# Loads behind the first head transfers, and six weight products split in three passes, in a retention and mixture-of-experts kernel

## The chip, the cores and the metric

The kernel runs on the eight cores of one Trainium2 chip. Every core runs the same program on its own inputs, with no traffic between cores. The metric is the device time of the slowest core in microseconds (us). PE is TensorE, ACT ScalarE, DVE VectorE, POOL GpSimd, and SP is the engine that issues most DMAs.

## The reference, cut to what matters

The input `x` holds 2048 tokens of 128 features. It is normalised to `xn`, and the result is `x` + two-layer retention of `xn` + mixture of experts of `xn`:

```python
for i in range(2):                       # retention, 16 heads of 8, decay D
    ln_x = layer_norm(x, ln1_g[i], ln1_b[i])
    q, k, v, xo = split(ln_x @ proj_w[i] + proj_b[i])
    ret = ((q @ k.T) * D) @ v            # causal, per head
    x = x + (ret * silu(xo)) @ reto_w[i] + reto_b[i]
    h = layer_norm(x, ln2_g[i], ln2_b[i])
    x = x + gelu(h @ ffn1_w[i] + ffn1_b[i]) @ ffn2_w[i] + ffn2_b[i]
# mixture of experts, 8 experts, top 2, and a shared one:
h = silu(xf @ w1[e].T + b1[e]) * (xf @ w3[e].T + b3[e])
y = y + cw[:, e:e + 1] * (h @ w2[e].T + b2[e])
```

All is in float32.

## The kernel before, in words

Each core owns 256 tokens. Since the retention state depends on all earlier tokens, it computes layer 0 for all 2048 tokens, in four macro tiles of 512 tokens which are numbered 0, 1, 3, 2 in the order of work; macro 3 holds the core's own tokens in its second half. Layer 1 is computed for the own 256 tokens, and for the others only as far as keys and values, which go into one state. The experts and the shared expert are ten units (`up` and `down` steps) on the own tokens. Rows are kept transposed: 128 features on the partitions and tokens in the free direction. So a weight product is one matmul of a 128x128 weight by 128x512 rows in layer 0, and by 128x256 in layer 1.

The work is cut in steps, such as `q.3.0` (queries of macro 3, layer 0), and the order of the steps on each engine is written out in five texts, `PE`, `ACT_STEPS`, `DVE`, `POOL` and `SP`. Each engine goes through its text from first to last and cannot pass a step whose wait is not over. The digits behind a slash in `PE` are the PSUM banks of a step; a step waits until the reader of the step before in that bank is done (`wait_free`). There are seven such banks, and one for the retention.

What a macro goes through at entry: `stats` (DVE, waits for the load of the macro), `var` (POOL, two power operations), `norm` (DVE), `spread` (four transposes on PE, then ACT applies gain and offset and writes `rows_n`, a ring of three), then the products `q`, `k`, `x`, `v`. ACT takes q, k and x out of PSUM, and DVE takes v. SP then copies q and v within SBUF into the places of their heads (`q_heads`, line 469, four DMAs; `v_turned`, line 478, two DMAs). `score` (PE, 64 small matmuls in four banks) needs the head transfer of q; DVE masks three banks, ACT and POOL the fourth; `pv` follows. `base` and `centre` make the transposed residual `xT`. `centre_w`, `fold_ffn`, `fold_rows` and `gain_w` prepare weights. After `reto` the squares are summed (`turn_r`) and a `spread` of kind 2 (kind 3 in layer 1) is written by DVE, for the four `ffn1` products.

SP first issues loads without a wait: half of x.0, weights 0.0 (q, x, k, v of layer 0, 256 KB), x.1, x.3, x.2, the decays, weights 0.1 (576 KB: reto, ffn2, ffn1), unit 0, the third small table (508 KB), weights 1.0, unit 1, weights 1.1 and unit 2. ACT issues the other half of x.0, two small tables, the own tokens and b2. Then SP goes through its text. The two products that the change rewrites are line 1034 (q, k, x) and line 1157 (ffn1), each one float32 matmul.

## Time and profile before

| What | Value |
|---|---|
| median of three runs | 161.69 us (160.11 to 162.13) |
| the profiled execution | 159.58 us |
| its span on the slowest core, core 4 | 157.5 us (the cores: 154.5 to 157.5) |
| PE busy | 148.0 us, 94% of the span |
| DVE, ACT, POOL busy | 88.2, 82.4, 48.7 us |
| HBM read | 7.93 MB |

The span runs from the first to the last instruction of a core; the time of the execution holds 2.1 us more. PE is the busiest engine, but its records overlap and the clock is not the same in all of them, so the chain of waits and the stretches below say more than the share.

### The profile page before, as it was taken

Reading aid. Unit: us, or ns where it says so; the run is one execution under the profiler, and the core shown is the slowest. Engines: PE = TensorE matmul, PEld = TensorE weight load, DVE = VectorE, ACT = ScalarE, POOL = GpSimd, SP = SyncE. Lnnn points to the kernel's source line nnn. Section 1 sums busy time; section 2 is a strip of 40 time slices with the busy share of each in tenths; the row PEclk is TensorE's granted clock in tenths of the full one; section 3 lists DMA queues with packets and bytes.
Section 4 is the critical chain, followed back from the end, with each engine's and each line's share of the span. In section 5 each row is a group of like instructions: output and inputs, shape, how many; then the busy total and the mean of one; then the engine's idle time right before and its main releaser. Section 6 shows DMA issues by size and latency. Waiting matters only on the chain.

```text
span 157.5 us, 5661 instructions; the slowest of 8 cores (154.5 to 157.5 us)
## 1 busy us (share of the span) xinstructions
PE 148.0 (94%) x2340; PEld 103.4 (66%) x2340; DVE 88.2 (56%) x237; ACT 82.4 (52%) x189; POOL 48.7 (31%) x66
## 2 busy tenths in 40 slices
PE   6998917999999999999999999999999999999993
PEld 2355605777748777665845596754568878889892
DVE  1679933448694647674754371531257568462473
ACT  1964651639644698608455465254234832259450
POOL 8659830211244430026000351152045712020020
PEclk9999995579999999999999999999999999999998
DMA  5899971201110010300000030300001003321501
GB/s 111 188 291 317 305 242 66 58 28 58 35 40 4 17 54 4 67 4 4 4 6 0 6 99 5 100 0 4 2 0 37 27 11 100 104 93 29 179 0 33
DMA packets 5672, 10.77 MB, mean 68 GB/s; under 512 B 904, under 2 KB 2192, under 8 KB 5648
## 3 DMA queue, kind: packets, MB, share of 16 engines
q1 hardware_dynamic: 4912, 9.76, 21.5%
q10 hardware_dynamic: 736, 0.66, 1.9%
q8 instruction: 18, 0.29, 0.8%
q14 instruction: 6, 0.05, 0.1%
HBM read 7.93 MB, written 0.13 MB: 51 GB/s over the span
## 4 chain that ended last, share of the span: by engine, by line
PE 89%; DMA 6%; SPq 1%; DVE 1%; ACT 1%; issue 1%
PE banks L1193 11%; PE banks L1157 10%; PE banks L1165 10%; PE banks L1104 8%; PE banks L1034 7%; PE banks L986 6%; PE banks L1125 6%; DMA q_heads<-qT 6%; PE banks L1203 6%; PE banks L1051 5%; PE banks L1139 3%; PE banks L1211 3%; PE banks L1149 3%; PE banks L1025 2%; PE banks L1090 2%; PE banks L1001 1%
## 5 line engine op out<-in xcount | busy, mean ns | idle before, releaser
L870 DVE TENSOR_TENSOR scores<-banks,decays_s 128x512 f32<-128x512 f32 x27 | 17.0, 684 | 7.8 <-PE banks L1104 7.8
L1193 PE MATMUL banks<-xT,unit_s 128*128 128x256 f32 x80 | 19.8, 382 | 0.0
L545 POOL TENSOR_TENSOR scores<-scores,decays_s 128x512 f32<-128x512 f32 x9 | 11.5, 1274 | 24.7 <-ACT scores L577 24.7
L1165 PE MATMUL banks<-gelus,layer_s 128*128 128x512 f32 (+1 forms) x40 | 18.7, 556 | 0.0
L1157 PE MATMUL banks<-rows_n,layer_s 128*128 128x512 f32 (+1 forms) x40 | 17.5, 564 | 0.0
L577 ACT ACTIVATE gelus<-banks,biases 128x512 f32<-128x512 f32 (+1 forms) x20 | 12.3, 644 | 9.8 <-PE banks L1157 9.6
L679 ACT ACTIVATE silus<-banks,small 128x256 f32<-128x256 f32 x20 | 9.5, 473 | 14.2 <-PE banks L1193 13.0
L1104 PE MATMUL banks<-q_heads,kT 32*64 32x128 f32 x576 | 12.6, 310 | 4.4 <-DMA q_heads<-qT 4.4
L1193 PEld LDWEIGHTS banks<-xT,unit_s 128*128 128x128 f32 x80 | 14.6, 190 | 2.2 <-issue 0.5
L577 ACT ACTIVATE scores<-banks 128x512 f32<-128x512 f32 x9 | 5.4, 598 | 19.2 <-PE banks L1104 19.2
L1034 PE MATMUL banks<-rows_n,layer_s 128*128 128x512 f32 (+1 forms) x30 | 15.1, 604 | 0.0
L1104 PEld LDWEIGHTS banks<-q_heads,kT 32*64 32x64 f32 x576 | 10.1, 149 | 6.6 <-issue 6.1
L614 ACT ACTIVATE banks<-banks 128x128 f32<-128x128 f32 x34 | 9.0, 264 | 10.1 <-PE banks L1211 10.1
L526 POOL TENSOR_SCALAR var_eps<-square_sums 128x4 f32<-128x4 f32 (+1 forms) x10 | 1.9, 194 | 39.0 <-ACT banks L614 28.3
L935 DVE SCALAR_TENSOR_TENSOR hidden<-banks,small,silus 128x256 f32<-128x256 f32 x20 | 9.6, 479 | 5.9 <-ACT silus L679 5.8
L539 POOL TENSOR_TENSOR q_decayed<-qT,small 128x512 f32<-128x512 f32 (+1 forms) x5 | 5.8, 1160 | 18.4 <-PE banks L1139 15.8
L986 PE MATMUL banks<-zeros 128*128 128x512 f32 x16 | 10.0, 775 | 1.4 <-DVE zeros L965 1.4
L1203 PE MATMUL banks<-unit_s,hidden 128*128 128x128 f32 x80 | 10.8, 278 | 0.3 <-DVE hidden L935 0.3
L1125 PEld LDWEIGHTS banks<-scores,v_heads 128*32 128x32 f32 x576 | 8.5, 110 | 4.0 <-issue 4.0
L1203 PEld LDWEIGHTS banks<-unit_s,hidden 128*128 128x128 f32 x80 | 10.2, 192 | 1.3 <-issue 0.9
L557 POOL TENSOR_TENSOR k_group<-kv_tok,small 128x256 f32<-128x256 f32 x8 | 5.8, 726 | 15.9 <-DVE kv_tok L906 15.5
L1157 PEld LDWEIGHTS banks<-rows_n,layer_s 128*128 128x128 f32 x40 | 7.0, 190 | 5.1 <-issue 4.6
(133 smaller groups left out, 260.2 us busy)
## 6 DMA issues: line engine op xcount, KB each, us to landing
unit_s<-in_units SPq DMA_DIRECT2D x10, 384.0 KB, 3.3
layer_s<-in_layer_w SPq DMA_DIRECT2D x2, 576.0 KB, 13.1
q_heads<-qT SPq DMA_DIRECT2D x16, 64.0 KB, 2.4
v_turned<-v_tok SPq DMA_DIRECT2D x8, 128.0 KB, 2.5
res<-in_x SPq DMA_DIRECT2D x3, 256.0 KB, 8.8
layer_s<-in_layer_w SPq DMA_DIRECT2D x2, 256.0 KB, 9.3
small<-in_small SPq DMA_DIRECT2D x1, 508.0 KB, 12.8
decays_s<-in_decays SPq DMA_DIRECT2D x1, 256.0 KB, 9.9
```

The costliest lines, as they stand in the source:

```text
L545: pool.tensor_tensor(mine, mine, over(decays_s[:, QUADS - 1], 2 * SIDES), ALU.mult).then_inc(masked.sem, 1)
L577: return act.activation(to, source, func, **more).then_inc(made.done[made.bank(step, j)], 1)
L870: taken(step, r, dve.tensor_tensor(scores[:, score_slot(step), r], p, over(decays_s[:, r], 2 * SIDES), ALU.mult))
L935: taken(step, 0, dve.scalar_tensor_tensor(out=hidden[:, u % 2, k, :], in0=bank(step)[:, OWN:2 * OWN], scalar=col("b3")[:, b:b + 1], in1=si ...
L986: done(pe.matmul(ret[:], zeros[:, 0:P], zeros[:], start=True, stop=True))
L1034: done(pe.matmul(to[:, c], weight(kind, l), normed(("spread", t, w))[:, c], start=True, stop=True))
L1104: ins = pe.matmul(to, kT[quad(r), n, at], q_heads[quad(r), n, half * PAIR:(half + 1) * PAIR, at], start=True, stop=True, skip_group_check= ...
L1125: ins = pe.matmul(ret[quad(r), tokens(2 * g + i, a)], v_heads[:, n, a, 2 * g + i, r, j * QP:(j + 1) * QP], scores[:, slot, r, i * SIDES + ...
L1157: done(pe.matmul(to[:, c], weight("ffn1", l, f), normed(("spread", t, w))[:, c], start=True, stop=True))
L1165: done(pe.matmul(to, weight("ffn2", l, f), gelus[:, n, f, c], start=(f == 0), stop=(f == FFN - 1)))
L1193: ins = pe.matmul(to[:, n * OWN:(n + 1) * OWN], unit_s[:, u % UP_RING, a:a + P], xnT, start=True, stop=True)
L1203: ins = pe.matmul(tile_of(to, i if u < UNITS - 1 else 0), tile_of(hidden[:, u % 2, k], i), unit_s[:, u % UP_RING, (4 + k) * P:(5 + k) * P] ...
```

## The change

Three edits. First, on SP the load of x.2 comes behind the decays, and the large loads stand in the `SP` text as steps of their own: unit 0 and weights 0.1 behind the head transfers of macro 0, and the others among those of macros 1, 3 and 2. Second, each q, k, gate (`x`) and ffn1 product becomes three float32r matmuls into the same bank: high weights by high rows, low weights by high rows, high weights by low rows. ACT writes the high parts by a copy into a float32r tile, POOL the low parts by a subtraction: four times for weights (`w_hi`, `w_lo`; 384 or 512 columns) and eight times more for rows (the copy behind each entry `spread` is in that step; `hi` and `lo` for the others). v, reto, ffn2, keys and values of layer 1 and the units stay float32. Third, the orders and banks of all engines are written anew, and there are six warm-up matmuls at the start for eight.

```diff
 F32 = mybir.dt.float32
+F32R = mybir.dt.float32r
 ALU = mybir.AluOpType
 ACT = mybir.ActivationFunctionType
 AX_X = mybir.AxisListType.X
...
+SPLIT = (3 + FFN) * P
 
...
 PE = """
-    warm.0 warm.1 warm.2 warm.3 cbias/0 warm.4 spread.0.0/1 warm.5 warm.99 warm.6 q.0.0/2 k.0.0/3 centre.0/4 v.0.0/5
-    spread.1.0/6 turn_k.0.0/0 x.0.0/1 spread.3.0/2 q.1.0/3 v.1.0/4 score.0.0.0/6502 q.3.0/1 spread.2.0/3 fold_ffn.0/2
-    fold_rows.1/6 score.0.0.1/5103 pv.0.0.0 k.3.0/4 k.1.0/2 pv.0.0.1 kv.0.0/65 v.3.0/3 turn_k.1.0/1 x.1.0/0 inter.0.0
-    score.1.0.0/2561 reto.0.0/4 x.3.0/0 score.1.0.1/3125 k.2.0/6 pv.1.0.0 turn_r.0.2/0 turn_k.3.0/4 pv.1.0.1
-    score.3.0.0/5361 q.2.0/2 spread.0.2/0 centre.1/4 centre.3/1 score.3.0.1/5326 ffn1.0.0.0/4 up.1.0/0 up.0.0/1 up.1.1/5
-    up.0.1/6 kv.1.0/32 turn_k.2.0/4 v.2.0/1 ffn1.0.0.2/6 ffn1.0.0.3/4 ffn2.0.0.0/0 ffn1.0.0.1/1 inter.1.0 kv.2.0/56
-    ffn2.0.0.1 reto.1.0/2 pv.3.0.0 score.2.0.0/3415 turn_r.1.2/6 pv.3.0.1 x.2.0/2 ffn2.0.0.2 kv.3.0/35 spread.1.2/4
...
+    warm.0 warm.1 warm.2 warm.3 cbias/0 warm.98 spread.0.0/1 warm.99 v.0.0/2 q.0.0/3 x.0.0/4 k.0.0/5 spread.1.0/6
+    turn_k.0.0/1 spread.3.0/2 kv.0.0/30 spread.2.0/5 v.3.0/1 score.0.0.0/4203 q.3.0/6 v.1.0/1 q.1.0/5 x.1.0/4 k.1.0/2
+    centre.0/0 score.0.0.1/6154 q.2.0/2 turn_k.1.0/6 k.3.0/0 fold_ffn.0/1 kv.1.0/56 v.2.0/0 turn_k.3.0/1 centre.3/3 pv.0.0.0
+    score.1.0.0/2564 centre.2/0 up.0.1/1 pv.0.0.1 centre.1/3 inter.0.0 score.1.0.1/2560 k.2.0/4 pv.1.0.0 reto.0.0/3
+    turn_k.2.0/1 pv.1.0.1 kv.2.0/20 x.3.0/5 inter.1.0 kv.3.0/64 turn_r.0.2/1 fold.1/3 fold_rows.1/5 reto.1.0/0 x.2.0/2
+    score.3.0.0/4613 spread.0.2/5 turn_r.1.2/0 up.1.0/2 up.0.0/3 pv.3.0.0 score.3.0.1/4610 spread.1.2/5 up.1.1/3
+    ffn1.0.0.1/2 ffn1.0.0.0/0 pv.3.0.1 ffn1.0.0.2/4 inter.3.0 ffn1.0.0.3/6 ffn2.0.0.0/1 reto.3.0/5 ffn1.1.0.2/3 ffn2.0.0.1
+    turn_r.3.2/2 ffn2.0.0.2 score.2.0.0/4065 ffn2.0.0.3 ffn1.1.0.0/3 spread.3.2/2 ffn1.1.0.1/4 pv.2.0.0 score.2.0.1/5063
+    turn_r.0.1/1 ffn2.1.0.0/2 ffn1.3.0.0/4 ffn1.3.0.2/3 pv.2.0.1 ffn1.3.0.1/5 ffn2.3.0.0/0 inter.2.0 ffn2.3.0.1 ffn1.3.0.3/1
...
+    spread.3.3/6 down.5/2 down.6/5 ffn1.3.1.2/4 ffn1.3.1.1/0 ffn1.3.1.3/1 ffn1.3.1.0/6 up.7.0/3 up.7.1/2 ffn2.3.1.0/5
+    up.8.1/4 ffn2.3.1.1 up.8.0/6 ffn2.3.1.2 ffn2.3.1.3 down.7/0 up.9.1/1 turn_r.3.4/3 up.9.0/2 down.8/6 down.9/5 last/4
...
 ACT_STEPS = """
-    fill.4 fill.5 base.0 spread.0.0 q.0.0 k.0.0 centre.0 spread.1.0 v.0.0 spread.3.0 x.0.0 q.1.0 score.0.0.0 q.3.0
-    spread.2.0 gain_w v.1.0 score.0.0.1 base.2 base.3 k.1.0 base.1 k.3.0 x.1.0 v.3.0 score.1.0.0 x.3.0 score.1.0.1 k.2.0
-    turn_r.0.2 score.3.0.0 q.2.0 centre.1 centre.3 score.3.0.1 ffn1.0.0.0 up.0.0 up.0.1 up.1.0 up.1.1 ffn1.0.0.2 ffn1.0.0.3
...
+    fill.4 fill.5 w_hi.0.0 spread.0.0 q.0.0 v.0.0 k.0.0 x.0.0 spread.3.0 spread.1.0 spread.2.0 base.0 q.3.0 q.1.0 x.1.0
+    k.1.0 v.1.0 centre.0 base.3 k.3.0 score.0.0.0 q.2.0 w_hi.0.1 score.0.0.1 base.2 centre.3 base.1 centre.2 score.1.0.0
+    v.3.0 centre.1 up.0.1 gain_w w_hi.1.0 score.1.0.1 w_hi.1.1 k.2.0 v.2.0 x.3.0 turn_r.0.2 x.2.0 score.3.0.0 turn_r.1.2
+    up.0.0 hi.0.2 up.1.0 score.3.0.1 up.1.1 ffn1.0.0.1 hi.1.2 ffn1.0.0.2 ffn1.0.0.0 ffn1.0.0.3 ffn1.1.0.2 turn_r.3.2
+    score.2.0.0 ffn1.1.0.0 ffn1.1.0.1 hi.3.2 score.2.0.1 turn_r.0.1 ffn1.3.0.0 ffn1.3.0.2 ffn1.3.0.1 ffn1.3.0.3 turn_r.2.2
...
 DVE = """
-    stats.0 norm.0 cbias shift.0 stats.1 stats.3 stats.2 norm.1 norm.3 v.0.0 turn_k.0.0 centre_w.0 norm.2 v_turn.0.0
-    score.0.0.0 v.1.0 fold_ffn.0 fold_rows.1 shift.3 shift.2 score.0.0.1 shift.1 centre_w.1 v_turn.1.0 kv.0.0 turn_k.1.0
-    v.3.0 gated.0.0 score.1.0.0 reto.0.0 v_turn.3.0 score.1.0.1 turn_k.3.0 score.3.0.0 spread.0.2 score.3.0.1 up.0.0 up.0.1
...
+    stats.0 norm.0 stats.2 stats.1 stats.3 v.0.0 shift.0 norm.1 shift.1 cbias norm.3 shift.3 turn_k.0.0 norm.2 kv.0.0
+    v_turn.0.0 v.3.0 shift.2 score.0.0.0 v.1.0 centre_w.0 score.0.0.1 turn_k.1.0 v_turn.1.0 fold_ffn.0 kv.1.0 v.2.0
+    turn_k.3.0 score.1.0.0 v_turn.3.0 gated.0.0 up.0.1 score.1.0.1 centre_w.1 turn_k.2.0 reto.0.0 v_turn.2.0 kv.2.0
+    gated.1.0 kv.3.0 fold.1 fold_rows.1 reto.1.0 score.3.0.0 spread.0.2 up.0.0 up.1.0 score.3.0.1 spread.1.2 up.1.1
...
 POOL = """
-    fill.1 fill.0 fill.2 fill.3 var.0 tables var.1 var.3 q.0.0 var.2 x_bias q.1.0 score.0.0.0 score.0.0.1 q.3.0 score.1.0.0
-    score.1.0.1 turn_r.0.2 score.3.0.0 score.3.0.1 q.2.0 score.2.0.0 turn_r.1.2 turn_r.3.2 score.2.0.1 turn_r.0.1 kvtok.0.1
...
+    fill.0 fill.2 fill.1 fill.3 var.0 w_lo.0.0 tables lo.0.0 var.1 var.3 var.2 q.0.0 lo.3.0 lo.1.0 lo.2.0 q.1.0 score.0.0.0
+    w_lo.0.1 score.0.0.1 score.1.0.0 q.3.0 x_bias score.1.0.1 w_lo.1.0 w_lo.1.1 q.2.0 turn_r.0.2 score.3.0.0 turn_r.1.2
+    lo.0.2 score.3.0.1 lo.1.2 turn_r.3.2 score.2.0.0 lo.3.2 score.2.0.1 turn_r.0.1 kvtok.0.1 turn_r.2.2 kvtok.0.0 turn_r.3.1
...
 SP = """
-    q.0.0 v.0.0 q.1.0 v.1.0 q.3.0 v.3.0 q.2.0 v.2.0 down.0 down.1 v.3.1 q.3.1 down.2 down.3 down.4 down.5 down.6
+    load.x.2 v.0.0 q.0.0 load.unit.0 load.weights.0.1 v.3.0 v.1.0 q.1.0 q.3.0 load.unit.1 load.unit.2 v.2.0 load.small.2
+    load.weights.1.0 load.weights.1.1 q.2.0 v.3.1 q.3.1 down.0 down.1 down.2 down.3 down.4 down.5 down.6
 """
 
         square_sums = sb("square_sums", [P, MACROS, 5, NT])
         kv_w = sb("kv_w", [P, 2 * P])
         rows_n = sb("rows_n", [P, N_RING, MT])
+        rows_hi = sb("rows_hi", [P, N_RING, MT], F32R)
+        rows_lo = sb("rows_lo", [P, N_RING, MT], F32R)
+        layer_hi = sb("layer_hi", [P, LAYERS, SPLIT], F32R)
+        layer_lo = sb("layer_lo", [P, LAYERS, SPLIT], F32R)
         var_eps = sb("var_eps", [P, MACROS, 5, 2, NT])
         rstd = sb("rstd", [P, MACROS, 5, 2, NT])
         zeros = sb("zeros", [P, MT])
@@ -371,6 +378,10 @@
         normed_ready = Count(sem("entry_normed"), "dve", {"norm": 1})
         shift_ready = Count(sem("base_shift_ready"), "dve", {"shift": 1})
         based_ready = Count(sem("entry_based"), "act", {"base": 1})
+        weights_hi = Count(sem("weights_hi_ready"), "act", {"w_hi": 1})
+        weights_lo = Count(sem("weights_lo_ready"), "pool", {"w_lo": 1})
+        rows_hi_ready = Count(sem("rows_hi_ready"), "act", {"hi": 1, **{("spread", t, 0): 1 for t in range(MACROS)}})
+        rows_lo_ready = Count(sem("rows_lo_ready"), "pool", {"lo": 1})
         eps_added = Count(sem("eps_added"), "pool", {"turn_r": 1})
         kv_w_ready = Count(sem("kv_weights_ready"), "act", {"gain_w": 1})
         rstd_ready = Count(sem("rstd_ready"), "pool", {"var": 2, "turn_r": 1})
@@ -399,10 +410,18 @@
         def base_of(t, l):
             return xT[:, t] if l == 0 else res[:, t]
 
+        def ring_slot(step):
+
+            return [s for s in ORDER_OF["pe"] if s[0] == "spread"].index(step) % N_RING
+
         def normed(step):
-
-            own = [s for s in ORDER_OF["pe"] if s[0] == "spread"]
-            return rows_n[:, own.index(step) % N_RING]
+            return rows_n[:, ring_slot(step)]
+
+        def split_cols(part):
+
+            a = where_w[("q", "ffn1")[part]][0]
+            width = (3, FFN)[part] * P
+            return slice(a, a + width), slice(part * 3 * P, part * 3 * P + width)
 
         def wait_ring(eng, step):
             last = before("pe", step, N_RING, ("spread",))
@@ -444,16 +463,18 @@
             load_weights(0, 0)
             load_x(1)
             load_x(LAST)
-            load_x(2)
             sp.dma_start(decays_s[:], decays.rearrange("p (r n) -> p r n", r=QUADS)).then_inc(s_decays, 16)
-            load_weights(0, 1)
-            load_unit(0)
-            sp.dma_start(small_s[2][:], small_3).then_inc(s_small[2], 16)
-            load_weights(1, 0)
-            load_unit(1)
-            load_weights(1, 1)
-            load_unit(2)
             for step in ORDER_OF["sp"]:
+                if step[0] == "load":
+                    kind, n = step[1], step[2:]
+                    if kind == "x":
+                        load_x(*n)
+                    elif kind == "weights":
+                        load_weights(*n)
+                    elif kind == "unit":
+                        load_unit(*n)
+                    elif kind == "small":
+                        sp.dma_start(small_s[2][:], small_3).then_inc(s_small[2], 16)
                 if step[0] == "q":
                     t, l = step[1:]
                     n, c = seq(t, l) % 2, cols_of(l)
@@ -555,6 +576,16 @@
                     own = (t, g) == (LAST, 1)
                     decay = over(col("decay_k"), 2) if own else col("decay_k_group").rearrange("p (i n) -> p i n", n=P)
                     pool.tensor_tensor(k_group[:, n, i], kv_tok[:, n, i, 0:P], decay, ALU.mult).then_inc(k_group_ready.sem, 1)
+                elif kind == "w_lo":
+                    l, part = step[1:]
+                    a, b = split_cols(part)
+                    pool.wait_ge(weights_hi.sem, weights_hi.at(("w_hi", l, part)))
+                    pool.tensor_tensor(layer_lo[:, l, b], layer_s[:, l, a], layer_hi[:, l, b].bitcast(F32), ALU.subtract).then_inc(weights_lo.sem, 1)
+                elif kind == "lo":
+                    t, w = step[1:]
+                    c, slot = norm_cols(w), ring_slot(("spread", t, w))
+                    pool.wait_ge(rows_hi_ready.sem, rows_hi_ready.at(("spread" if w == 0 else "hi", t, w)))
+                    pool.tensor_tensor(rows_lo[:, slot, c], rows_n[:, slot, c], rows_hi[:, slot, c].bitcast(F32), ALU.subtract).then_inc(rows_lo_ready.sem, 1)
                 elif kind == "x_bias":
                     pool.wait_ge(s_small[2], 16)
                     pool.tensor_tensor(out_bias[:], col("lnf_b"), col("sb2"), ALU.add).then_inc(s_bias_sum.sem, 1)
@@ -606,6 +637,18 @@
                     wait_made(act, step)
                     act.wait_ge(s_small[0], 16)
                     take(step, 0, normed(step), bank(step), ACT.Identity, scale=col("ln1_g", 0), bias=col("ln1_b", 0))
+                    made.wait_taken(act, step)
+                    act.activation(rows_hi[:, ring_slot(step)], normed(step), ACT.Copy).then_inc(rows_hi_ready.sem, 1)
+                elif kind == "hi":
+                    t, w = step[1:]
+                    c, slot = norm_cols(w), ring_slot(("spread", t, w))
+                    made.wait_taken(act, ("spread", t, w))
+                    act.activation(rows_hi[:, slot, c], rows_n[:, slot, c], ACT.Copy).then_inc(rows_hi_ready.sem, 1)
+                elif kind == "w_hi":
+                    l, part = step[1:]
+                    a, b = split_cols(part)
+                    act.wait_ge(s_w[l][part], 16)
+                    act.activation(layer_hi[:, l, b], layer_s[:, l, a], ACT.Copy).then_inc(weights_hi.sem, 1)
                 elif kind == "turn_r":
                     t, w = step[1:]
                     wait_made(act, step)
@@ -978,6 +1021,16 @@
             def wait_rows(t, w):
                 made.wait_taken(pe, ("spread", t, w))
 
+            def split_product(to, l, at, t, w, c):
+
+                slot = ring_slot(("spread", t, w))
+                hi, lo = [parts[:, l, at:at + P] for parts in (layer_hi, layer_lo)]
+                pe.wait_ge(weights_lo.sem, weights_lo.at(("w_lo", l, 0 if at < 3 * P else 1)))
+                pe.wait_ge(rows_lo_ready.sem, rows_lo_ready.at(("lo", t, w)))
+                pe.matmul(to, hi, rows_hi[:, slot, c], start=True, stop=False)
+                pe.matmul(to, lo, rows_hi[:, slot, c], start=False, stop=False)
+                return pe.matmul(to, hi, rows_lo[:, slot, c], start=False, stop=True)
+
             def step_of(step):
                 kind = step[0]
                 if kind == "warm":
@@ -1028,10 +1081,7 @@
                     t, l = step[1:]
                     c, w = cols_of(l), 0 if l == 0 else 1
                     to = product(step)
-                    if seq(t, l) in (0, MACROS):
-                        pe.wait_ge(s_w[l][0], 16)
-                    wait_rows(t, w)
-                    done(pe.matmul(to[:, c], weight(kind, l), normed(("spread", t, w))[:, c], start=True, stop=True))
+                    done(split_product(to[:, c], l, where_w[kind][0], t, w, c))
                 elif kind == "v":
                     t, l = step[1:]
                     to = product(step)
@@ -1151,10 +1201,7 @@
                     t, l, f = step[1:]
                     c, w = cols_of(l), 2 if l == 0 else 3
                     to = product(step)
-                    if seq(t, l) in (0, MACROS):
-                        pe.wait_ge(s_w[l][1], 16)
-                    wait_rows(t, w)
-                    done(pe.matmul(to[:, c], weight("ffn1", l, f), normed(("spread", t, w))[:, c], start=True, stop=True))
+                    done(split_product(to[:, c], l, (3 + f) * P, t, w, c))
                 elif kind == "ffn2":
                     t, l, f = step[1:]
                     c, n = cols_of(l), seq(t, l) % 2
```

## Rows read from the trace of the kernel before

**Rows 1.** Cores: span from first to last instruction, granted clock of TensorE.
```profile
core 4: 157.5 us, clock 0.965
core 6: 154.8 us, clock 0.989
```
**Rows 2.** The chain of waits in order of time: start, length, what.
```profile
11.99 0.87 PE banks L1034 x2
...
15.53 8.97 DMA q_heads<-qT
24.63 2.01 PE banks L1104 x64
...
42.17 1.14 PE banks L1104 x63
...
49.47 1.03 PE banks L1125 x64
...
59.72 0.69 PE banks L1090 x48
...
60.99 0.89 PE banks L1042 x8
...
82.53 0.86 PE banks L1165 x2
...
151.18 1.74 PE banks L1193 x8
152.94 0.48 ACT silus L679
```
**Rows 3.** The page's groups: busy, mean ns of one, idle before and releaser.
```profile
L1104 PE MATMUL banks<-q_heads,kT 32*64 32x128 f32 x576 | 12.6, 310 | 4.4 <-DMA q_heads<-qT 4.4
```
**Rows 4.** Stretches of core 4: length, busy time by engine, granted clock, DMA share, GB/s.
```profile
15.50:24.60 9.10, 4.14 (x24) 2.95 (x24) 5.49 (x13) 4.94 (x7) 4.87 (x6) 0.94 0.85 263
24.60:34.00 9.40, 9.37 (x151) 6.98 (x155) 3.79 (x10) 3.17 (x6) 1.27 (x1) 0.51 0.16 38
...
126.00:157.50 31.50, 28.91 (x370) 24.77 (x368) 17.57 (x47) 12.90 (x31) 3.54 (x6) 0.99 0.23 69
```
**Rows 5.** Groups of instructions on PE's weight load, ACT and POOL.
```profile
L1157 PEld LDWEIGHTS banks<-rows_n,layer_s 128*128 128x128 f32 x40 | 7.0, 190 | 5.1 <-issue 4.6
...
L577 ACT ACTIVATE scores<-banks 128x512 f32<-128x512 f32 x9 | 5.4, 598 | 19.2 <-PE banks L1104 19.2
L602 ACT ACTIVATE res<-res,base_shift,rstd 128x128 f32<-128x128 f32 x16 | 6.5, 482 | 0.1
L577 ACT ACT_TABLE_LOAD x8 | 10.3, 1283 | 0.1
...
L545 POOL TENSOR_TENSOR scores<-scores,decays_s 128x512 f32<-128x512 f32 x9 | 11.5, 1274 | 24.7 <-ACT scores L577 24.7
```
**Rows 6.** DVE in order of time, 8 to 22 us: start, length, instruction.
```profile
12.42 0.86 DVE L765 BATCH_NORM_STATS2 stats<-res 128x6 f32<-128x128 f32 x4
...
13.92 3.14 DVE L785 TENSOR_SCALAR norm_tok<-res,mean_var,rstd 128x128 f32<-128x128 f32 x8
...
16.98 0.68 DVE L806 TENSOR_TENSOR v_tok<-banks,small 128x512 f32<-128x512 f32 x1
...
19.92 1.10 DVE L785 TENSOR_SCALAR norm_tok<-res,mean_var,rstd 128x128 f32<-128x128 f32 x4
```
**Rows 7.** SP's issues in order of time: start, length, instruction.
```profile
13.66 2.46 SPq L469 DMA_DIRECT2D q_heads<-qT  x4
17.68 1.14 SPq L478 DMA_DIRECT2D v_turned<-v_tok  x2
```
**Rows 8.** DMA issues of the page: count, KB each, median us from issue to landing.
```profile
q_heads<-qT SPq DMA_DIRECT2D x16, 64.0 KB, 2.4
...
decays_s<-in_decays SPq DMA_DIRECT2D x1, 256.0 KB, 9.9
```

40 lines of the change are left out of this document (16 added, 24 removed).

## The prediction

> **What bounds the kernel now.** I read the cores first: core 4 sets the time and a core with a higher mean clock is 2.7 us shorter [rows 1]. Then the chain of waits: apart from one DMA and a few last steps it is PE throughout, piece behind piece, from 24.63 us to 152.94 us [rows 2]. So from 24.63 us a microsecond less of PE work is a microsecond gained, as long as nothing new makes PE wait. Ahead of that stands the one large hole: the chain goes from the first q product (11.99 us) by the head transfer (8.97 us, where the same transfer takes 2.4 us in the median [rows 8]) to the first score, and PE sits idle for 4.4 us [rows 3]. Third, the stretches: PE is busy 4.14 of the 9.10 us up to 24.6, and in the next 9.40 us the granted clock is 0.51, so PE ran at 1.2 GHz for nearly all of it, behind the idle time [rows 4]. The same score piece costs 2.01 us there and 1.14 later [rows 2]. From 126 us to the end PE is idle for only 2.6 of 31.5 us [rows 4].
>
> **The passes, on PE.** A float32 product of 512 columns leaves two records and takes 0.86 us (L1165 x2 [rows 2]), 0.43 per record; one of 256 columns takes 0.87 for four records (L1193 x8 [rows 2]), 0.43 per product. No row shows a float32r pass. From above: a pass costs as much as a half product, 0.43 us for 512 columns. From below: records of 128 columns follow each other at 0.11 us (L1042 x8, 0.89 us [rows 2]), and no weight load and matmul of this trace go faster with a full array, so 0.11. I take a pass as half a record, 0.216 us, since one rounded operand has no low part to go through; this lies between the ends and not near either. The weight load ahead of each pass (190 ns each, overlapped [rows 5]; it follows at 0.11 in L1042) hides under 0.216, and just under 0.108 for 256 columns. The Trainium skill, page FP8 and Floating Point Precision, section TensorE Precision Notes, gives true float32 four passes and a reduced reading one, which makes 0.215 us of the 0.86. With my value three passes are 0.65 us, 0.21 less than now; with the ends they are 0.33 or 1.30 us. There are 12 + 16 such products of 512 columns and 3 + 4 of 256 (0.11 less each): 5.9 + 0.8 = 6.7 us less PE work.
>
> **The splits, beside PE.** ACT gets twelve copies (0.60 us for 512 columns, as its copy of scores [rows 5]), some 6.5 us, and POOL twelve subtractions at up to 1.27 us [rows 5], some 14 us. Fewer changes between Silu and Gelu in its order save ACT about four table loads of 1.28 us [rows 5]. On average both have room. What counts is delay: between `spread` and its product there are now 0.6 + 1.27 us more. In layer 0 from the second macro on and in layer 1 other PE steps lie between (`down.5 down.6`, 1.8 us, in front of the last ffn1), and I charge 1.5 us for what isn't covered. At the start nothing covers them. DVE suffers beside POOL: eight norms take 3.14 us while POOL works, 0.39 each, and four take 1.10 us with POOL idle, 0.28 each [rows 6]. So a DVE step next to a subtraction loses about 0.1 us, in the 1.5 us above.
>
> **The loads, and what they bring.** The decays' DMA, issued at the place that x.2 now has, landed 9.9 us after its issue [rows 8], which is at about 12.9 us; the large loads are behind it in the same queue and did not hold it up much, so x.2 lands now at 12.5 to 12.9. Taken alone, the head transfer of macro 0 shrinks from 8.97 us to about 4.2 (2.46 us for four issues [rows 7], and 2.4 from the last one, less its own 0.6). But DVE's order puts `stats.2` first, ahead of `stats.1`, `stats.3` and `v.0.0`, and DVE passes nothing. Before, `stats.2` was the last of the three, starting at 12.42 and over by 13.92 [rows 6], the others done while the loads came in. Now three of 1.5 us begin at 12.7: 17.2, then `v.0.0` until 17.9, where before it ended at 17.66 [rows 6]. SP has `v.0.0` (1.14 us) ahead of `q.0.0`, and it too waits: q's four DMAs are issued from 19.0 instead of 13.66 [rows 7] and land at about 23.3. ACT has `v.0.0` ahead of `k.0.0`, so `turn_k` waits as well. PE is done with v, q, gate and k of macro 0 at about 14.5 (split included), and `spread.1.0` needs a norm that ends at 19.2: idle for 4.7 us, about the same as now, and with the same result, some 9 us at 1.2 GHz. Then come, partly at that clock, three spreads, `turn_k`, `kv`, `v.3.0`, each behind its norm: the first score begins at about 26, 1.4 us later than now.
>
> **From there to `pv.1.0.1`.** After it ACT is the bound: its order from `base.0` (27.5) to `score.1.0.1` has four bases of 1.6 us (four of 0.48, overlapping [rows 5]), 20 copies of 0.5 to 0.7 and two v spreads of 0.8, 19 us in a row, and banks and `pv` wait for it. This gives 47 for `score.1.0.1`, 1.3 for POOL's mask, and `pv.1.0.1` over at 49.5, where it is over at 50.5 now (49.47 + 1.03 [rows 2]). More work is behind PE then. Done earlier are `q.2.0` 0.86, `v.2.0` 0.89, three centres and `turn_k.2.0` at 0.44, `up.0.1` 0.87 and `kv.1.0` 0.69 [rows 2]: 5.1 us of today's remaining work; still to do are `x.3.0` 0.65, a `turn_r` and `fold_rows` (0.5 each): 1.6. The larger loads now land among this: unit 0 and weights 0.1 at 27, needed at 31; the small table at about 45, needed by ACT at 45.5 (`up.0.1`), weights 1.0 and 1.1 at 46 and 48, needed at 46 and 47.5. No cover is left there, and 1 us is charged. If they came 3 us later, ACT and behind it DVE would wait that long.
>
> **The sum.** The end of PE's work now: 152.94. Position at `pv.1.0.1`: -1.0. Work moved: -5.1 + 1.6 = -3.5. Passes still to come: 16 ffn1 and `x.2.0` at 0.21, and 0.8 in layer 1: -4.4. Uncovered splits +1.5, late loads +1.0. Together -6.4 us, so the profiled execution of 159.58 us becomes 153.2. It stands 1.3% below the median of the runs, 161.69; in their terms 155.2. Its runs lie up to 1.6 us apart from each other, and I say **155.0 us**.
>
> **Forecast (0.48).** As summed, own range 151 to 159: the pass at 0.216, the start no earlier, gain from passes and from work put into the start.
>
> **Rival A, the start does come early (0.24).** x.2 lands by 10.5, or DVE's order costs less than I read. Then heads go out at 15 to 16, PE is idle for about 1 us where it was idle for 4.4, and the score starts at 19 to 20, with the clock at 2.4 GHz as before the hole. For it: the stretch up to 24.6 has a DMA share of 0.85 [rows 4], and nothing stands behind x.2 now. Against it: the queue gives x.2 the decays' place. It gives 5 us of start and 4 us of clock (9.4 us at 0.51 against 5), less what ACT's queue takes back, 2: 155 - 7 = 148 us.
>
> **Rival B, the splits and loads starve PE (0.16).** Place: rows_lo ahead of q.3.0 and q.1.0, then the small table ahead of `up.0.1`. The Trainium skill, page SBUF — State Buffer, section SBUF: two separate sides, calls the ports that DVE and GpSimd share an exclusive lock, so a DVE step with two inputs in SBUF would wait out a whole subtraction. The eight norms in 3.14 us speak against a full wait, 0.1 us each [rows 6]. Four whole waits of 1.27 us in the chain to the first score are 5 us: 160 us, and with loads 2 us late 162. No difference by the measurement.
>
> **Rival C, slower: a float32r pass costs a half product (0.12).** Place: every pass. At 0.43 us three passes are 1.30 for 0.86; against my sum each product of 512 columns costs 0.65 more and of 256 columns 0.32: 28 x 0.65 + 7 x 0.32 = 20 us, of which ACT's bound start hides about 4. 155 + 16 = 171 us. It decides from 0.29 us per pass, at which the passes give nothing back; between 0.29 and 0.43 the kernel turns slower. Nothing in the trace excludes it; the weight load's own 190 ns [rows 5] would, if it did not overlap, be 0.41 a pass and come to the same.
>
> **The numbers.** 2% of 161.69 is 3.2 us, about what a measurement of this kernel can tell from no change: faster is below 158.5, slower above 164.9. Faster: A 0.24 and the forecast's 0.46: 0.70. Within 2%: B 0.14, the forecast's tail 0.02, C with a middling pass price 0.02: 0.18. Slower: C 0.10 and B 0.02: 0.12. The range 146 to 163 leaves out C and the tails of A and B, together under 0.2.
>
> **What would show it.** In the changed profile: records of 512 columns that follow at 0.216 on the new line (at 0.43: C). A first stats of macro 2 that waits for a DMA until 12.5 us, a head DMA issued at about 19, PE idle for more than 4 us ahead of the second spread, and a granted clock near 0.5 behind it (none of these: A). ACT without idle time between 28 and 47. PE's last product at about 146.5. Idle PE ahead of q.3.0 or DVE waiting for POOL points to B. The forecast is wrong if the first score starts below 22 or the pass is dearer than 0.25.

## The result, and the profile after

The changed kernel takes **162.35 us** (median of 20 runs, 160.07 to 166.04); the kernel before, run beside it on the same chip, 160.55 us (159.24 to 162.57). The ratio is **1.0093, interval 1.0055 to 1.0131**. The time lies inside the predicted range, but on the other side of the kernel before: 155.0 us and a gain of 4% were forecast, and the change costs 0.9%.

The profiled execution took 162.89 us. Its cores (span, granted clock) lie far apart, and from about 147 us on all eight ran at a granted clock of 0.81, which cost them 0.7 to 1.8 us and which no core of the kernel before shows; this state comes and goes from execution to execution and is not put down to the change. Where sizes matter I use medians over the eight cores.

```profile
core 3: 161.1 us, clock 0.951
core 4: 154.4 us, clock 0.981
```

**What came out as forecast: the start.** The vector engine (DVE) in order of time on core 3, start and length first, against [rows 6]:

```profile
11.39 0.87 DVE L808 BATCH_NORM_STATS2 stats<-res 128x6 f32<-128x128 f32 x4 [3.98 <-DMA res<-in_x]
...
15.79 0.68 DVE L849 TENSOR_TENSOR v_tok<-banks,small 128x512 f32<-128x512 f32 x1
...
20.15 3.11 DVE L828 TENSOR_SCALAR norm_tok<-res,mean_var,rstd 128x128 f32<-128x128 f32 x4
```

`stats.2` waits for x.2 (until 11.39, forecast 12.5 to 12.9), `v.0.0` stands behind three sets of statistics, and the head DMA of macro 0 is issued at 17.77 instead of 13.66 [rows 7]. The four norms of the last row take 3.11 us, where four took 1.10 [rows 6]. The first score starts at 24.7 us in the median of the cores, where it was 23.9.

**What did not: 38 to 57 us.** PE on core 3 in order of time; in brackets the idle time ahead of a piece and what the profile takes to have ended it:

```profile
40.31 0.94 PE L1154 MATMUL banks<-q_heads,kT 32*64 32x128 f32 x43 [0.15 <-issue]
...
46.54 0.50 PE L1030 MATMUL banks<-rows_hi,layer_hi 128*128 128x512 f32 x1
46.87 0.40 PE L1031 MATMUL banks<-rows_hi,layer_lo 128*128 128x512 f32 x1
47.11 0.39 PE L1032 MATMUL banks<-rows_lo,layer_hi 128*128 128x512 f32 x1
51.27 1.39 PE L1175 MATMUL banks<-scores,v_heads 128*32 128x64 f32 x64 [3.77 <-POOL scores L566]
52.59 2.08 PE L1199 MATMUL banks<-gateT,layer_s 128*128 128x512 f32 x2
...
55.42 1.10 PE L1175 MATMUL banks<-scores,v_heads 128*32 128x64 f32 x64
```

The three passes of a product follow each other at 0.23 us, near the 0.216 I took. Then PE stands still ahead of `pv.1.0.0` for 3.77 us, and behind it one float32 product (two records) takes 2.08 us, where the same product takes 1.12 in e14 at full clock. All eight cores stop at this very instruction, for 1.3 to 3.8 us. The stretches (length; busy time of PE, weight load, DVE, ACT, POOL; granted clock, DMA share, GB/s):

```profile
15.00:25.00 10.00, 5.15 (x88) 4.53 (x88) 9.09 (x28) 7.04 (x11) 9.16 (x9) 0.81 0.52 126
...
28.00:47.00 19.00, 18.85 (x519) 15.87 (x518) 14.58 (x26) 15.04 (x31) 8.77 (x7) 1.00 0.58 161
...
42.00:51.00 9.00, 5.50 (x203) 4.16 (x201) 6.48 (x11) 5.47 (x11) 5.04 (x6) 1.00 0.72 198
51.00:57.00 6.00, 5.73 (x195) 4.06 (x197) 2.09 (x4) 0.41 (x1) 2.70 (x2) 0.72 0.01 3
```

SP's issues in the same trace, in order of time:

```profile
41.35 0.57 SPq L477 DMA_DIRECT2D small<-in_small  x1
41.96 1.55 SPq L457 DMA_DIRECT2D layer_s<-in_layer_w  x2
```

The small table and the weights of layer 1 go out from 41.35; the DMA engines are then 0.72 busy for 9 us, and the stop falls into that. After it the granted clock is 0.72.

**Who is waited for.** The row names POOL's mask of `score.1.0.1`. The kernel's own text speaks against it: `pv.1.0.0` waits for the mask of `score.1.0.0`, which POOL had done at 44.3. On five cores the releaser is "issue", nothing that the profile shows. And the stops have a period. PE pauses after 21 matmuls of `score.1.0.0` (core 3), after 6 of `inter.0.0` (core 1, 1.7 us), ahead of `pv.1.0.0` (all eight), after 55 of `pv.1.0.1` (core 1) and after 50 of `inter.1.0` (five cores, 0.4 to 1.0 us). Between one of these points and the next lie 125 matmuls three times (43 + 4 + 4 + 64 + 4 + 6, then 58 + 64 + 3, then 64 + 2 + 4 + 55) and 126 the fourth time. Each matmul has its weight load, so that is 250 PE instructions and a few waits. The profile's table of queues has an "instruction" queue:

```profile
q8 instruction: 19, 0.31, 0.8%
```

19 packets of 0.31 MB are 16 KB each, and 19 blocks of 256 instructions would hold PE's 4742 (2371 matmuls and as many weight loads). So the reading is: PE's instructions are fetched in blocks by DMA, and a block that comes late leaves PE without instructions. The start of each packet of this queue is in the trace, and it bears this out. Ahead of the stop at `pv.1.0.0` a packet starts 2.0 to 4.3 us after PE has passed the block boundary before it (after 6 of `inter.0.0`), and PE goes on 2.4 to 2.6 us after that start, on all eight cores. On core 3 the packet starts at 48.69 and PE goes on at 51.27. With the loads in front (e1b) the same packet starts 0.4 to 1.0 us after the boundary, and the stop is at most 0.6 us. The Trainium skill, page Runtime: NRT & Kernel Launch, section Instruction fetch mechanics, says that an engine's instructions are refilled in blocks of 16 KiB, 256 instructions, over a DMA queue of its own. The packets and the distance of 125 pairs agree. It also calls the cost of crossing a block "mostly hidden"; here it is not while bulk loads fill the DMA engines, nor in one place without them, as the experiments show.

**Accounts.** Two tables, medians over eight cores. For the first I cut each core's span into stretches of 2 us; "lost to the clock" is busy time times (1 − granted clock), summed; "work" is the rest of the busy time. About 1.0 us of the clock's part in the changed kernel, and 0.7 in e10, is the tail at 0.81. Rows further down are experiments.

| kernel | PE idle | lost to the clock | PE's work |
|---|---|---|---|
| before | 9.2 | 2.2 | 143.8 |
| changed | 14.4 | 5.4 | 138.6 |
| changed, one float32 product (e3) | 14.3 | 3.8 | 144.3 |
| changed, loads in front (e1b) | 13.1 | 4.1 | 138.0 |
| orders alone, loads in front (e10) | 11.6 | 3.2 | 142.9 |
| reordered start (e9b) | 12.8 | 1.7 | 138.8 |
| the same, `v.1.0` sooner (e14) | 11.0 | 0.0 | 139.0 |

| kernel | `pv.1.0.1` over at | PE matmuls up to there | from there to the end |
|---|---|---|---|
| before | 48.2 | 750 | 107.1 |
| orders alone (e10) | 51.1 | 832 | 106.5 |
| loads in front (e1b) | 53.0 | 842 | 102.5 |
| changed | 55.5 | 842 | 102.9 |
| e14 | 47.6 | 842 | 102.1 |

So the passes did take 5 us of work off PE. It came back as 5.2 us of idle time and 3.2 us lost to the clock, nearly all before 66 us or in the tail: from 62 to 122 us PE has no idle time in either kernel.

### The profile page after: what moved, and what is told of

Its sections match the earlier page's. It is cut to its first block, busy times and chain, and to the rows that moved or that the text cites. A ratio compares the mean times of both kernels' runs of the same rounds, so it can differ in the third digit from the quotient of the medians.

```text
span 161.1 us, 5748 instructions; the slowest of 8 cores (154.4 to 161.1 us)
## 1 busy us (share of the span) xinstructions
PE 146.2 (91%) x2371; PEld 109.8 (68%) x2371; DVE 92.1 (57%) x237; ACT 84.7 (53%) x199; POOL 66.2 (41%) x80
## 4 chain that ended last, share of the span: by engine, by line
PE 76%; DMA 9%; DVE 7%; SPq 2%; issue 2%; POOL 1%; ACT 1%; DVEq 0%
PE banks L1240 11%; PE banks L1212 10%; PE banks L1250 6%; PE banks L1154 5%; PE banks L1175 5%; DMA res<-in_x 5%; PE banks L1030 5%; PE banks L1101 5%; PE banks L1031 4%; PE banks L1032 4%; DMA layer_s<-in_layer_w 4%; PE banks L1199 4%; PE banks L1189 3%; PE banks L1258 3%; DVE norm_tok L828 3%; PE banks L1078 3%
## 5 line engine op out<-in xcount | busy, mean ns | idle before, releaser
L1240 PE MATMUL banks<-xT,unit_s 128*128 128x256 f32 x80 | 20.6, 389 | 0.0
L1030 PE MATMUL banks<-rows_hi,layer_hi 128*128 128x512 f32 (+1 forms) x35 | 18.9, 540 | 0.9 <-POOL rows_lo L588 0.9
L1212 PE MATMUL banks<-gelus,layer_s 128*128 128x512 f32 (+1 forms) x40 | 19.4, 571 | 0.0
L588 POOL TENSOR_TENSOR rows_lo<-rows_n,rows_hi 128x512 fp32r<-128x512 f32 (+1 forms) x10 | 11.6, 1160 | 10.6 <-ACT rows_hi L646 8.8
L1240 PEld LDWEIGHTS banks<-xT,unit_s 128*128 128x128 f32 x80 | 14.6, 194 | 1.7
L1175 PE MATMUL banks<-scores,v_heads 128*32 128x64 f32 x576 | 10.2, 224 | 3.8 <-POOL scores L566 3.8
L1031 PE MATMUL banks<-rows_hi,layer_lo 128*128 128x512 f32 (+1 forms) x35 | 13.4, 383 | 0.0
L1032 PE MATMUL banks<-rows_lo,layer_hi 128*128 128x512 f32 (+1 forms) x35 | 13.2, 377 | 0.0
L1154 PE MATMUL banks<-q_heads,kT 32*64 32x128 f32 x576 | 12.0, 295 | 0.2 <-issue 0.2
L949 DVE SCALAR_TENSOR_TENSOR kv_tok<-banks,rstd,bkv_rows 128x256 f32<-128x256 f32 x16 | 7.0, 479 | 7.8 <-PE banks L1101 7.7
L560 POOL TENSOR_TENSOR q_decayed<-qT,small 128x512 f32<-128x512 f32 (+1 forms) x5 | 6.5, 1297 | 11.9 <-PE banks L1189 8.0
```

What stands on the lines that cost most here:

```text
L588: pool.tensor_tensor(rows_lo[:, slot, c], rows_n[:, slot, c], rows_hi[:, slot, c].bitcast(F32), ALU.subtract).then_inc(rows_lo_ready.sem, 1)
L1030: pe.matmul(to, hi, rows_hi[:, slot, c], start=True, stop=False)
L1031: pe.matmul(to, lo, rows_hi[:, slot, c], start=False, stop=False)
L1032: return pe.matmul(to, hi, rows_lo[:, slot, c], start=False, stop=True)
L1154: ins = pe.matmul(to, kT[quad(r), n, at], q_heads[quad(r), n, half * PAIR:(half + 1) * PAIR, at], start=True, stop=True, skip_group_check= ...
L1175: ins = pe.matmul(ret[quad(r), tokens(2 * g + i, a)], v_heads[:, n, a, 2 * g + i, r, j * QP:(j + 1) * QP], scores[:, slot, r, i * SIDES + ...
```

## Experiments

What each computes is the same as in the reference unless said; "ratio" is always to the kernel before, with its 95% interval.

**The loads.** e1: the changed kernel with all eight loads (x.2 and seven large ones) in front of SP's order.

```diff
-    load.x.2 v.0.0 q.0.0 load.unit.0 load.weights.0.1 v.3.0 v.1.0 ... load.small.2
-    load.weights.1.0 load.weights.1.1 q.2.0 ...
+    load.x.2 load.weights.0.1 load.unit.0 load.small.2 load.weights.1.0 load.unit.1
+    load.weights.1.1 load.unit.2 v.0.0 q.0.0 v.3.0 v.1.0 ...
```

> The changed kernel with all loads issued at the start as before (x.2 ahead of them); passes and orders unchanged. Theory L (the third small table and the weights of layer 1, 1.34 MB, issued at 41 us, hold up PE at 45 to 56 us, through ACT's waits for them and through PE's own instruction fetches, which share the DMA engines): the idle time of 2 to 4 us ahead of pv.1.0.0 is gone, and ratio to the kernel before 0.97 to 0.985, although the head transfer of macro 0 is slow again. Theory P (the passes and splits themselves cost what they save): 1.00 to 1.02, and PE is idle at pv.1.0.0 as before.

0.985 (0.975 to 0.995), but from few runs; repeated with more:

> The changed kernel with all loads in front, once more and in more rounds: its first ratio, 0.985, came from few runs. If the move of the loads costs the 2.4% that it gave, the ratio is 0.98 to 0.99 (157 to 158.5 us). The profiled cores speak for less: their median span was 155.7 us with 155.2 before, and the form with loads in two lots came out at 0.9975 with more runs; if they are right, it is 0.99 to 1.00 (158.5 to 160 us), and the late loads cost 1 to 1.5%.

**0.9971 (0.9923 to 1.0019).** The more cautious of the two expectations held: against 1.0093 the late loads cost 1.2% (± 0.6), about 1.9 us, not the 2.4% that the first runs gave. This is a balance of two things. With all loads in front the first score comes at 27.2 us, in the median of the cores, and with the late loads at 24.7; from there to the end of `pv.1.0.1` the late form takes 30.8 us and this one 25.8. So moving the loads does help the start by 2.5 us, as it was meant to, and loses 5.0 behind it. PE in order of time on core 0: the big stop is gone, while the block boundaries can still be seen.

```profile
49.64 1.10 PE L1175 MATMUL banks<-scores,v_heads 128*32 128x64 f32 x64
...
53.65 0.33 PE L1175 MATMUL banks<-scores,v_heads 128*32 128x64 f32 x9 [0.50 <-issue]
...
57.51 0.47 PE L1189 MATMUL banks<-q_decayed,state 32*32 32x64 f32 x14 [0.94 <-issue]
```

e2 issues the small table and the weights of layer 1 at about 21 us instead.

```diff
-    load.weights.0.1 v.3.0 v.1.0 q.1.0 q.3.0 load.unit.1 load.unit.2 v.2.0 load.small.2 load.weights.1.0 load.weights.1.1 ...
+    load.weights.0.1 load.small.2 load.weights.1.0 load.weights.1.1 v.3.0 v.1.0 q.1.0 q.3.0 load.unit.1 load.unit.2 v.2.0 ...
```

> The changed kernel with the third small table and the weights of layer 1 issued at about 21 us, right behind weights 0.1, instead of at 41. Theory L: they land by 29 us, ACT never waits for them, PE has no idle time over 0.7 us between 38 and 60 us, ratio to the kernel before 0.965 to 0.985. Rival: the 1.9 MB in a row delay v.3.0, q.1.0 and q.3.0 transfers by 3 us or more, and the time stays at 1.00 to 1.01.

1.013 (1.0065 to 1.0195). ACT now waits for no load, and PE still stops, at a block boundary, after 21 matmuls of `score.1.0.0`. PE on core 1:

```profile
39.09 0.65 PE L1154 MATMUL banks<-q_heads,kT 32*64 32x128 f32 x21
42.15 1.57 PE L1154 MATMUL banks<-q_heads,kT 32*64 32x128 f32 x43 [2.40 <-issue]
```

So it is not data that come too late that cost here; the transfers themselves do. e8 puts half of the loads in front and half behind the heads of macro 0, and was run twice.

```diff
+    load.x.2 load.weights.0.1 load.unit.0 load.small.2 load.weights.1.0 v.0.0 q.0.0 load.weights.1.1 load.unit.1 load.unit.2
+    v.3.0 v.1.0 q.1.0 q.3.0 v.2.0 q.2.0 ...
```

> The changed kernel with its loads in two lots: weights 0.1, unit 0, the small table and weights 1.0 at the start, weights 1.1, units 1 and 2 right behind the head transfer of macro 0 (about 21 us). Theory L and F: all loads land by 27 us, before PE's dense small matmuls begin; head transfer by 23 us, first score at 25, no idle time named issue over 0.7 us between 30 and 56: ratio 0.975 to 0.985. Rival: as the loads in front alone, 0.985, or the fetch at 34 to 42 us still comes late: 1.00.

> The changed kernel with its loads in two lots, as before (weights 0.1, unit 0, the small table and weights 1.0 in front, weights 1.1 and units 1 and 2 behind the heads of macro 0), timed again, since its first runs lay between 157.7 and 162.1 us and gave no verdict. If the loads' place was the whole loss, it stands with the form that has all loads in front: ratio 0.98 to 0.99 (157 to 158.5 us), with no idle 'issue' of PE over 0.7 us. If the second lot still disturbs the fetches, as the loads at 21 us did, 1.00 to 1.01.

The first gave no verdict (157.7 to 162.1 us), the second **0.9975 (0.9926 to 1.0025)**: the same as all loads in front. Of the stops named "issue" only the one after 50 matmuls of `inter.1.0` is left at size, 0.9 to 1.2 us on every core.

**Is it the fetch?** e6 adds to the kernel *before*, which has no late loads, two spare loads of 832 KB each behind `v.2.0`, into a tile that nothing reads; e11 adds one.

```diff
+                if step[0] == "spare":
+                    for n in range(2):          # e11: range(1)
+                        sp.dma_start(spare[:, n], layer_w[n]).then_inc(s_spare, 16)
```

> The kernel before with two spare loads of 832 KB each (the layer weights, into a tile that nothing reads), issued by SP behind v.2.0 at about 64 us, where no load is under way and PE is never idle. Theory F (PE's instruction fetches share the DMA engines with loads, and a load of over 1 MB makes PE run out of instructions): PE idle for 1 to 3 us in one or two places between 64 and 72 us, in the middle of score or pv and named issue; ratio 1.01 to 1.02. Rival D (the idle time in the changed kernel is a wait for data): no idle time there, ratio 1.000, since nothing waits for the spare tile and SP has time until q.3.1.

> The kernel before with one spare load of 832 KB behind v.2.0 (issued at about 63 us) instead of two; the tile that it fills is used by nothing. With two, PE stopped on all cores in the middle of score.2.0.0 for 1.9 to 3.0 us and the kernel was 2.6% slower. If the stop is a fetch of instructions that waits behind the queued transfers, it scales with what is queued: with half the bytes the transfers are over by about 66 us, before PE has used up what it holds, so the stop is under 0.5 us or gone and the ratio at most 1.005. If any bulk load beside the running kernel costs as such (a port of the memory, more work of the queues), half the loss is left: 1.013 and an idle of 1 to 1.5 us.

Two loads: **1.0263 (1.0189 to 1.0336)**. One: **1.0018 (0.997 to 1.0066)**. With two, all eight cores stop at one and the same matmul, for 1.9 to 3.0 us. PE on core 6 in order of time:

```profile
69.39 0.47 PE L1110 MATMUL banks<-q_heads,kT 32*64 32x128 f32 x14
72.25 1.03 PE L1110 MATMUL banks<-q_heads,kT 32*64 32x128 f32 x50 [2.40 <-issue]
```

The stretches around it:

```profile
66.00:69.90 3.90, 3.85 (x141) 2.24 (x116) 3.25 (x6) 0.00 (x0) 1.27 (x1) 1.00 0.97 352
69.90:72.25 2.35, 0.00 (x0) 0.00 (x0) 0.00 (x0) 0.00 (x0) 0.00 (x0) 1.00 0.37 143
72.25:80.00 7.75, 7.75 (x192) 5.24 (x192) 2.63 (x7) 3.77 (x11) 2.45 (x3) 0.78 0.02 4
```

With one, PE on core 0:

```profile
69.87 0.47 PE L1110 MATMUL banks<-q_heads,kT 32*64 32x128 f32 x14
70.55 1.03 PE L1110 MATMUL banks<-q_heads,kT 32*64 32x128 f32 x50 [0.21 <-issue]
```

The same instruction, after the same 14 matmuls: 2.40 us behind two loads, 0.21 behind one. Not on every core, though: behind one load the stop is at most 0.21 us on six cores, 0.48 on core 2 and 1.85 on core 6.

```profile
69.78 1.03 PE L1110 MATMUL banks<-q_heads,kT 32*64 32x128 f32 x50 [1.85 <-issue]
```

With two loads all engines of core 6 stand still in the 2.35 us, and then the clock is 0.78 for 8 us. With half the bytes the loss is not half but, by the ratio, none: what counts is whether the transfers are still under way when the next block has to come. The packets of the instruction queue show it. In the kernel before, the packet for this block starts 0.8 to 1.4 us after PE has passed the boundary before it; behind one load 1.1 to 2.0, and 3.45 on core 6, the one that stopped; behind two loads 3.4 to 4.6 on all eight. In all three, PE passes this point 2.2 to 2.9 us after that start. On core 6 with two loads no such packet starts between 60.4 and 69.85 us, and then one does (the DMA queues from 69.85 to 72.25 us):

```profile
q8 instruction: 1, 0.02, 2.5%
```

That the fetch is what comes late, and that PE's stop ends with it, is thus shown; why its packet starts late while the loads are under way is not. The Trainium skill, page DMA: Bandwidth & Descriptors, section Queues, rings and completion order, says that each DMA engine takes turns between queues packet by packet. Taking turns alone would let a fetch of 16 KB through at a small share of the traffic's time; here it starts 2.3 to 3.4 us later than in the kernel before.

**The passes, the splits, the orders.** Three kernels leave the three passes out and take one float32 matmul with the normed rows for each product: e3 (late loads, splits still made), e13 (loads in front, splits still made), e10 (loads in front, no splits).

```diff
-                pe.matmul(to, hi, rows_hi[:, slot, c], start=True, stop=False)
-                pe.matmul(to, lo, rows_hi[:, slot, c], start=False, stop=False)
-                return pe.matmul(to, hi, rows_lo[:, slot, c], start=False, stop=True)
+                return pe.matmul(to, layer_s[:, l, a:a + P], rows_n[:, slot, c], start=True, stop=True)
```

> The changed kernel with one float32 matmul instead of the three passes in each of the 35 products; the splits are still made and waited for. If a row of passes costs 0.69 to 0.89 us against 0.86 to 1.06, PE work rises by 0.17 x 28 + 0.08 x 7 = 5.3 us, and the ratio to the kernel before is 1.035 to 1.045. If PE's waits absorb it, or the shape change eats the gain: 1.01 to 1.02.

> The changed kernel with all loads in front and each product one float32 matmul with the normed rows, the splits of weights and rows still made (what is computed stays the same). Without the splits this form was at 1.017. If the splits cost nothing beside the float32 products it stands there too (1.01 to 1.02); if they cost the 1.5 us that the prediction charged, at 1.025 to 1.03 (164 to 165 us). Against the form with passes and all loads in front it gives the worth of the passes: 5.5 us of PE's work by the account of busy time, 3.5 us if only the ratio of the two forms with late loads is asked.

> The changed kernel's five orders and banks alone: all loads in front, each product one float32 matmul with the normed rows, and neither the splits of the weights nor those of the rows (what is computed stays the same). With the passes and all loads in front the ratio was 0.985, and the one-float32 form of the changed kernel was 2.2% slower than its passes. If the splits cost nothing in those orders, this run is at 1.00 to 1.01 (160 to 161 us); if the splits cost ScalarE and GpSimd what they take in the start and in the first layer, it is at 0.985 to 0.995, that is, the passes are worth less than they save on PE by the price of their splits. If it came out over 1.02, the orders themselves would be the loss, paid for by the passes. First score at about 24 us, a float32 product of 512 columns at about 0.86 us.

e3 1.0313 (1.0209 to 1.0416), e13 1.0251 (1.019 to 1.0313), e10 **1.0174 (1.0029 to 1.032)**. By differences: the passes are worth 2.2% with late loads (3.5 us) and 2.8% with loads in front (4.5 us); the splits cost 0.8%, within what these runs can tell from nothing; the late loads, between e3 and e13, cost 0.6% (± 1.2); and **the new orders alone make the kernel 1.7% slower**, about 2.8 us, with an interval from 0.5 to 5.1. For e10 I had expected 1.00 to 1.01 or less; it lies above, towards the case in which the orders are the loss and the passes pay for it. PE has next to no idle time from 26 us to the end of `pv.1.0.1` in this form, as on core 3:

```profile
26.00:50.58 24.58, 24.46 (x662) 17.89 (x649) 19.64 (x35) 16.74 (x35) 9.23 (x8) 1.00 0.26 68
```

e7 is the other corner: orders and loads of before, with passes, the splits put in where their inputs were ready.

```diff
-ACT  fill.4 fill.5 base.0 spread.0.0 ... score.3.0.0 q.2.0 centre.1 ...
+ACT  fill.4 fill.5 base.0 w_hi.0.0 spread.0.0 ... score.3.0.0 q.2.0 hi.0.2 centre.1 ...     (and so on, POOL's lo likewise)
```

> Passes and splits alone: orders, banks and loads of the kernel before, with the hi and lo steps inserted in ACT's and POOL's orders. If the passes keep what they save on PE (35 products, 0.17 us each in layer 0): ratio 0.97 to 0.98. If the splits' delay in front of q.0.0 and the ffn1 products takes it back: 0.99 to 1.01, with PE idle ahead of the first products of each macro.

1.0846 (1.0761 to 1.0931). The waits of PE on core 3 (total us, times, longest) say why:

```profile
PE banks L1031 <- POOL rows_lo L589: 17.2, 8, 4.2
```

Eight waits, 17.2 us in all, for the low part of the rows. Passes don't fit the old orders: some reordering has to come with them. (How good my places were is part of this number.)

**The start.** e5 puts the loads of the kernel *before* behind its first head transfers.

```diff
-            load_weights(0, 1)
-            load_unit(0)
-            ...
             for step in ORDER_OF["sp"]:
+                if step[0] == "load":           # after q.0.0 and v.0.0
+                    load_weights(0, 1)
+                    load_unit(0)
+                    ...
```

> The kernel before with one edit: the large loads (weights 0.1, unit 0, small table, weights 1.0, unit 1, weights 1.1, unit 2) are issued together behind q.0.0 and v.0.0. Orders, float32 products and x.2 as before. Theory H (the head transfer alone holds PE): first score at 20 instead of 24.6, ratio 0.97. Theory L (loads among PE's work hold up its instruction fetches and what needs them): centre_w.0 on DVE waits for weights 0.1 until 23, and PE has idle time of 1 to 3 us named issue between 24 and 36 us; ratio 1.00 to 1.02.

1.0086 (1.0047 to 1.0125). The first score comes at 19.2 us instead of 23.9, and then PE waits 3.6 to 5.8 us for DVE, which stands behind a step that waits for weights 0.1. e4 reorders DVE's start in the changed kernel so that `v.0.0` comes before `stats.3` and `stats.2`.

```diff
-    stats.0 norm.0 stats.2 stats.1 stats.3 v.0.0 shift.0 norm.1 shift.1 cbias norm.3 shift.3 turn_k.0.0 norm.2
+    stats.0 norm.0 stats.1 v.0.0 shift.0 norm.1 shift.1 cbias stats.3 norm.3 shift.3 stats.2 turn_k.0.0 norm.2
```

> The changed kernel with DVE's first steps in the order of the loads: stats.1, v.0.0, norm.1, stats.3, norm.3, stats.2. Theory S (the start is held by stats.2, which waits for x.2 until 11.4 us with v.0.0 behind it): v.0.0 done at 12.5 instead of 16.5, head DMA issued at about 14, first score at 19 to 21 instead of 25.1, no clock of 0.5 behind it; everything up to ACT's wait for the small table comes 4 us earlier, ratio 0.975 to 0.985. Rival: ACT and the late loads take it back, since SP issues the small table only behind v.2.0: 1.00 to 1.01 with a longer idle time of PE at 42 to 52 us.

1.0109 (1.0019 to 1.0198). The heads of macro 0 go out at 14.6 us, 3 us sooner, and the first score still starts at 25.0: on PE `spread.2.0` and `v.3.0` stand ahead of it, and their norms, beside POOL. e9 takes that up too, with loads in two lots.

```diff
-PE   turn_k.0.0/1 spread.3.0/2 kv.0.0/30 spread.2.0/5 v.3.0/1 score.0.0.0/4203 q.3.0/6 v.1.0/1 q.1.0/5 ...
+PE   turn_k.0.0/1 spread.3.0/2 kv.0.0/30 score.0.0.0/4203 spread.2.0/5 v.3.0/1 q.3.0/6 v.1.0/1 q.1.0/5 ...
-DVE  stats.0 norm.0 stats.2 stats.1 stats.3 v.0.0 shift.0 norm.1 shift.1 ... v_turn.0.0 v.3.0 shift.2 score.0.0.0
+DVE  stats.0 norm.0 stats.1 stats.3 v.0.0 shift.0 stats.2 norm.1 shift.1 ... v_turn.0.0 score.0.0.0 v.3.0 shift.2
-POOL q.0.0 lo.3.0 lo.1.0 lo.2.0
+POOL lo.3.0 lo.1.0 q.0.0 lo.2.0
+SP   load.x.2 load.weights.0.1 load.small.2 v.0.0 q.0.0 load.weights.1.0 load.unit.0 load.weights.1.1 ...
```

> The changed kernel with its loads in two lots (weights 0.1 and the small table in front; weights 1.0, unit 0, weights 1.1, units 1 and 2 behind the heads of macro 0) and with the start of the vector engine reordered so that v.0.0 and turn_k.0.0 come before norm.2 and score.0.0.0 comes ahead of spread.2.0 and v.3.0 on PE. If the late loads cost their 2.4% through the fetches of the instruction queue and through ScalarE's wait for the small table, no idle of PE over 1 us with the releaser 'issue' is left between 38 and 56 us, ScalarE waits for no load, and the ratio to the kernel before is at most 0.985, as with all loads in front. If the start is bound by the head's transfers alone, the first score falls from 25.0 to about 21.5 us and the ratio to about 0.96 (153.5 us). If it is bound by VectorE's norms beside GpSimd, as the last reordering of the start suggested, the first score stays at 24 to 25 us and the ratio is 0.98 to 0.99 (157 to 158.5 us).

> The form with the reordered start and the loads in two lots once more, in more rounds and beside the variant of it: its first ratio, 0.987, came from few runs. With a first score at 19.3 us instead of 26 and a PE that loses 15.5 us in all to idle time and to 1.2 GHz (17.2 with all loads in front), it should be 0.98 to 0.99 (157 to 158.5 us).

0.9871 (0.9781 to 0.9962), repeated 0.9875 (0.9809 to 0.9941). The first score is at 19.3 us, 5.4 us ahead of the changed kernel's, yet most of that is given back at once: all eight cores wait 3.3 us behind it. PE on core 1 in order of time:

```profile
22.17 0.40 PE L1032 MATMUL banks<-rows_lo,layer_hi 128*128 128x512 f32 x1
25.91 1.46 PE L1092 MATMUL banks<-layer_s,rows_n 128*128 128x128 f32 x8 [3.34 <-DVE v_tok L849]
```

Its stretch:

```profile
24.00:30.00 6.00, 4.09 (x15) 3.52 (x16) 4.17 (x8) 1.33 (x4) 1.02 (x2) 0.72 0.59 163
```

`v.1.0` needs the bank that DVE empties in `v.3.0`, and DVE does `score.0.0.0` first. e12 put three products in front of `v.1.0`, DVE's `v.3.0` ahead of `score.0.0.0`, and `q.3.0` ahead of `v.1.0` for SP.

```diff
-PE   q.3.0/6 v.1.0/1 q.1.0/5 x.1.0/4 k.1.0/2
+PE   q.3.0/6 q.1.0/5 x.1.0/4 k.1.0/2 v.1.0/1
-SP   v.3.0 v.1.0 q.1.0 q.3.0
+SP   v.3.0 q.3.0 v.1.0 q.1.0
```

> The form with the reordered start and the loads in two lots, with the hole behind its first score closed: on PE q.1.0, x.1.0 and k.1.0 come before v.1.0, on the vector engine v.3.0 comes before score.0.0.0, and SP issues q.3.0 ahead of v.1.0. In the form it is made from the first score stood at 19.2 us, but PE then waited 3.3 us for v.3.0's copy out of its bank, and ran at 1.2 GHz for some 5 us behind that (2.2 us lost). If the place where the early start was given back is this hole, PE's idle there falls below 1.5 us, no stretch between 20 and 60 us has a granted clock under 0.9, and the ratio to the kernel before falls from 0.987 to about 0.965 to 0.975 (154.5 to 156 us). If the whole is held by ScalarE and VectorE until 50 us, as the prediction had it, the idle moves to a later wait, and the ratio stays at 0.98 to 0.99.

1.0072 (1.002 to 1.0125), slower, through SP's turn. DVE on core 1:

```profile
38.53 0.59 DVE L352 COPY v_heads<-v_turned 64x256 f32<-64x256 f32 x2 [4.53 <-DMA v_turned<-v_tok]
```

SP's issues there:

```profile
31.35 2.41 SPq L490 DMA_DIRECT2D q_heads<-qT  x4
33.80 1.20 SPq L499 DMA_DIRECT2D v_turned<-v_tok  x2
```

`q.3.0` goes out only once `score.0.0.1` has read its buffer, and `v.1.0`, ready since 30.0 us, stands behind it. PE then waits 3.2 us for DVE. e14 leaves SP's order alone, and puts only one product in front of `v.1.0` instead of three, so what each of the two brings against e12 is not separated:

```diff
-PE   score.0.0.0/4203 spread.2.0/5 v.3.0/1 q.3.0/6 v.1.0/1 q.1.0/5 x.1.0/4 k.1.0/2
+PE   score.0.0.0/4203 spread.2.0/5 v.3.0/1 q.3.0/6 q.1.0/5 v.1.0/1 x.1.0/4 k.1.0/2
-DVE  v_turn.0.0 score.0.0.0 v.3.0 shift.2 v.1.0
+DVE  v_turn.0.0 v.3.0 shift.2 score.0.0.0 v.1.0
```

> The form with the reordered start and the loads in two lots, with SP's order left as it was: on PE q.1.0 comes before v.1.0, and the vector engine does v.3.0 before score.0.0.0. The larger reordering was slower (1.007) since SP, waiting with q.3.0 for the head buffer that score.0.0.1 reads, issued v.1.0 only at 33.8 us, and PE stood 3.2 us behind it. If the hole of 3.3 us behind v.3.0 is what gave the early start back, PE's idle between 20 and 30 us falls from 3.3 to about 1 us, no other wait over 1.5 us comes before 60 us, and the ratio is 0.965 to 0.975 (154.5 to 156 us). If DVE and ACT bound the stretch up to 50 us anyway, the idle moves later and the ratio is 0.98 to 0.99.

**0.9639 (0.9562 to 0.9716), 154.29 us**: 3.6% faster than the kernel before and, by the ratios, 4.5% faster than the changed one, from the same passes. PE on core 4 in order of time:

```profile
23.00 0.40 PE L1032 MATMUL banks<-rows_lo,layer_hi 128*128 128x512 f32 x1
24.29 1.16 PE L1092 MATMUL banks<-layer_s,rows_n 128*128 128x128 f32 x8 [0.89 <-DVE v_tok L849]
```

Its stretch:

```profile
24.00:30.00 6.00, 5.71 (x90) 4.63 (x91) 5.97 (x11) 4.95 (x11) 1.94 (x2) 1.00 0.83 241
```

The hole is 0.9 us instead of 3.3, and in the profiled execution the granted clock stays at 1.00 on all cores; in its other executions some cores had 0.98 or 0.99. One pair of steps swapped on PE and one on DVE gave 2.4% against e9b: 1.8 us of idle time and 1.7 us of clock by the account.

## Why the prediction was wrong

**The bound.** Right: PE's chain sets the end, and a microsecond less of PE work is one gained, "as long as nothing new makes PE wait". The condition is what failed.

**The passes.** Forecast 0.216 us for a pass, measured 0.23, and 0.33 for the first of three behind a piece of another tile shape (46.54 to 46.87). PE's work fell by 5.2 us, forecast 6.7. The term that counted in my sum, -4.4 behind `pv.1.0.1`, came out as 106.5 - 102.5 = 4.0 us, of which 3.4 is PE's work and most of the rest the clock in the tail of e10. Rival C (a pass at 0.43) is refuted.

**The splits.** +1.5 forecast, 0.8% ± 1.6% measured: not contradicted. There are fourteen on each engine, four for weights and ten for rows, and not the twelve that I counted. They do touch the start: four norms beside POOL took 3.11 us, where I had 1.10 and 0.1 each more [rows 6]. Rival B named that place, on the rule that DVE and GpSimd lock a shared port (the Trainium skill, page SBUF — State Buffer, section SBUF: two separate sides). I had put its weight down by the eight norms in 3.14 us; here 2.0 us are lost in one set of four while POOL works from 20.36 to 24.5. Two of the four take 1.31 and 1.38 us and the others 0.34, and the POOL instructions beside the two take 1.27 and 1.26: this agrees with whole waits. It is so on five cores of eight (3.1 to 3.2 us for the four), on two the four take 1.12. Only the second of the two POOL instructions is a split; the first is the decay of q, which the kernel before has too.

**The start.** Right in its mechanism: DVE's order and not the transfer sets it, the heads go out late, PE idles as long as before (7.3 us up to 26 us, before 6.5), and a stretch at 1.2 GHz follows. I had the first score 1.4 us later; it is 0.8. Without the move of the loads it would be later still: 27.2 us with all of them in front (e1b).

**From there to `pv.1.0.1`: the step that failed.** Forecast -1.0 us, 49.5; measured +7.3, from 48.2 to 55.5 in the medians. Three errors add up in it.
- *The wrong engine.* I let ACT pace this stretch, "19 us in a row", and counted PE's extra steps there as hidden under it, 3.5 us gained later for nothing paid here. From 28 to 47 us ACT is busy for 15.04 of 19.00 on core 3 and PE for 18.85 (medians 14.4 and 17.7, where much of what PE lacks is stops at block boundaries). With the orders alone PE is full: idle for 0.02 us from 27 us to this point in the median, as before the change, while ACT is idle for 4.0 of the 19. There 82 more matmuls stand in front of this point (92 with the passes), and they push it back by their own length. It moves from 48.2 to 51.1, and the part behind it shrinks by only 0.6 us, not 3.5. Work moved between two places where PE is full is worth nothing, and [rows 4] show it full from 24.6 us on (9.37 of 9.40 us). Orders alone: forecast -4.5, measured +2.8 (0.5 to 5.1). This is 7 of the 8 us by which the sum was off. Of the 2.8, the account shows 2.4 as idle time and 1.0 as clock, against 0.9 less work. The idle time is 1.3 us more at the start, where PE waits for the norms, and 1.0 us between this point and 62 us, at block boundaries, where the kernel before has none; 0.7 of the clock is the tail. PE's work behind the point did shrink, by 2.7 us; most of that went into these two. Which of the moved steps brings how much I did not separate.
- *The late loads.* Charged at 1 us, as data that ACT might want too soon. Measured 1.9 us in time and 2.5 at `pv.1.0.1`, by another way: the fetches of PE's instructions. The waits for data that I named are there (ACT 0.6 to 3.5 us for the small table), but the stop at `pv.1.0.0` ends with the fetch on every core. I had read the instruction queue as 0.8% of the DMA's time and no more.
- *The splits and passes*: 1.9 us by this point (51.1 to 53.0), about as charged; the first score is by then 2.2 us later (25.0 to 27.2), so they lie in the start.

**The sum.** -6.4 forecast, +1.5 measured (0.93% of 160.55): orders +7.3, loads +0.9, the rest -0.3 together. The base also tilted it: core 4, on which I summed, has `pv.1.0.1` over at 50.5, the median core at 48.2.

**The rivals.** B, at 0.16, was nearest, with its time (160 to 162 us) and with part of its mechanism, but neither the splits nor the small table was the main cost. A (148 us, 0.24) did not happen in this kernel; what it described, a start at 19 to 20 us with the clock kept, is what e14 does, at 154.3 us and not 148. That the orders could be slower in themselves was in no rival. It was a reordering of five engines, and I had replayed one of its stretches and taken the rest as arithmetic.

## What to carry to other kernels

Before work counts as hidden, look at the engine it is moved to, in the stretch it is moved to: where that engine has no idle time, moving a step there gains nothing. Place bulk loads by what else the DMA engines must bring then, the instructions of a full engine among them, and keep them short: one load of 832 KB cost nothing by the ratio, though it stopped one core of eight for 1.85 us, where two in a row cost 2.6%. After a faster inner operation, look for the first bank or queue turn behind the start; a swap there on two engines was worth about as much as all the passes (2.4% against 2.2 to 2.8).

## Not expected of the hardware

- PE can stop every 125 matmul pairs under DMA load: 1.3 to 3.8 us behind 1.3 MB of loads, 1.9 to 3.0 us behind 1.7 MB, and behind 0.8 MB at most 0.2 us on six cores, 0.5 and 1.85 on two.
- It also stops for 0.7 to 1.2 us at one boundary with the DMA engines idle (after 50 matmuls of `inter.1.0`; their share from 55 to 58 us is 0.00 in e1b). There the instruction packet starts 1.3 to 1.4 us after the boundary before and PE goes on 2.2 to 2.9 us after it, some 3.6 to 4.2 us in all, while the 126 matmuls of the block take only 2.9. So a block of small matmuls that PE works off faster than that leads to a stop by itself; all eight cores of e14 have it too.
- A stop can cost more than itself. The two spare loads cost 4.2 us for a stop of 1.9 to 3.0. Behind the stop the granted clock falls to 0.5, which is 1.2 GHz, for 3 to 4 us on four of the eight cores (0.78 in the mean of 8 us on core 6) and stays at 1.00 on the others, with stops of 1.9 to 2.5 us. In the profile of e14, with no wait of PE over 1.7 us, it did not fall.
- float32r passes of 512 columns follow at 0.23 us, 0.69 for three against 0.86 for one float32 product [rows 2]: 20% less, not 25%.
